# A selective-scan block with a mixture of experts: raw up weights in room of their own, norm statistics ahead of the loop, and a new order of the work

**Profiler page.** How to read it: one execution, slowest core, us unless ns; L and a number is a source line. 1 busy time by engine, 2 the same in 40 slices (tenths; PEclk the granted TensorE clock), 3 DMA queues, 4 the chain that set the end, 5 groups by cost and what they waited for, 6 DMA issues and landing times.

```text
span 410.7 us, 6893 instructions
## 1 busy us (share of the span) xinstructions
PE 337.8 (82%) x2244; PEld 292.7 (71%) x2244; DVE 334.3 (81%) x674; ACT 315.5 (77%) x591; POOL 288.1 (70%) x322
## 2 busy tenths in 40 slices
PE   6756832589998988976789999798899999999992
PEld 6655621459787867755668777587788887999992
DVE  4398823997999999999889999998889999994340
ACT  3796407786997995889679889997799879884853
POOL 4276942993778988679876965987647688738355
PEclk9997755686999999989989999999899999999998
DMA  7196890029540000098200009750000000000000
GB/s 203 51 290 221 271 343 12 0 67 347 203 195 15 3 0 2 9 346 360 113 0 15 1 6 283 308 242 2 2 0 2 1 3 0 27 1 2 27 2 26
DMA packets 16292, 41.07 MB, mean 100 GB/s; under 512 B 1632, under 2 KB 11040, under 8 KB 13568
## 3 DMA queue, kind: packets, MB, share of 16 engines
q1 hardware_dynamic: 16256, 40.63, 28.0%
HBM read 39.32 MB, written 1.31 MB: 99 GB/s over the span
## 4 chain that ended last, share of the span: by engine, by line
PE 23%; POOL 19%; DVE 17%; ACT 15%; issue 11%; DMA 7%; SPq 6%; POOLq 0%; DVEq 0%; ACTq 0%
PE shared L632 12%; DVE da L1028 10%; POOL dbx L1258 6%; PE shared L716 5%; SPq L544 5%; DMA ring<-up_t 3%; POOL dbx L1264 3%; ACT da L828 3%; ACT L828 3%; PE y_ps L624 2%; DMA bc_scratch<-dbl 2%; PE shared L754 2%; DVE ring L1062 2%; POOL ffn_sum L1275 2%; DVE hc L1049 2%
## 5 line engine op out<-in xcount | busy, mean ns | idle before, releaser
L1028 DVE TENSOR_TENSOR_SCAN da<-da,dbx 128x256 f32<-128x256 f32 (+1 forms) x128 | 118.9, 951 | 16.9 <-ACT da L828 16.3
L828 ACT ACTIVATE da<-dt,a_neg 128x256 f32<-128x256 f32 (+1 forms) x192 | 97.2, 541 | 18.6 <-DVE hc L1049 10.9
L624 PE MATMUL y_ps<-ident,hc 128*128 128x128 f32 x512 | 83.9, 296 | 32.9 <-DVE hc L1052 23.3
L624 PEld LDWEIGHTS y_ps<-ident,hc 128*128 128x128 f32 x512 | 64.1, 151 | 50.5 <-DVE hc L1052 27.3
L1264 POOL TENSOR_TENSOR dbx<-u,bc 128x1024 f32<-128x1024 f32 x31 | 73.3, 2368 | 22.2 <-DVE da L1028 12.5
L1258 POOL TENSOR_TENSOR dbx<-u,bc 128x1024 f32<-128x1024 f32 x32 | 76.1, 2379 | 17.7 <-DVE da L1028 17.4
L632 PE MATMUL shared<-x2t_hi,ffn_hi 128*128 128x256 f32 (+1 forms) x216 | 78.2, 362 | 8.9 <-ACT ring L842 4.3
L716 PE MATMUL shared<-down_sb,ring 128*128 128x128 f32 x576 | 72.6, 276 | 3.7 <-DVE ring L1062 2.1
L716 PEld LDWEIGHTS shared<-down_sb,ring 128*128 128x128 f32 x576 | 68.3, 192 | 6.7 <-issue 3.2
L632 PE MATMUL shared<-x2t_hi,ffn_lo 128*128 128x256 f32 (+1 forms) x216 | 71.1, 329 | 0.0
L632 PE MATMUL shared<-x2t_lo,ffn_hi 128*128 128x256 f32 (+1 forms) x216 | 70.9, 328 | 0.0
(11 more groups left out here) (144 smaller groups left out, 488.5 us busy)
## 6 DMA issues: line engine op xcount, KB each, us to landing
bc<-bc_scratch SPq DMA_DIRECT2D x18, 1024.0 KB, 7.7
bc<-bc_scratch SPq DMA_DIRECT2D x24, 512.0 KB, 9.1
bc<-bc_scratch SPq DMA_DIRECT2D x8, 256.0 KB, 4.9
ring<-gate_t SPq DMA_DIRECT2D x1, 1152.0 KB, 10.5
down_sb<-down_t SPq DMA_DIRECT2D x1, 1152.0 KB, 12.4
ring<-up_t SPq DMA_DIRECT2D x1, 1152.0 KB, 13.0
x<-x_in SPq DMA_DIRECT2D x3, 256.0 KB, 4.3
ring<-conv_t SPq DMA_DIRECT2D x1, 512.0 KB, 4.5
```

The costliest lines, as they stand in the source:

```text
L624: final = nc.tensor.matmul(y_ps[:, i * P:(i + 1) * P], hc[:, m % 2, i * P:(i + 1) * P], ident[:], is_transpose=True, start=False, stop=(n ...
L828: final = nc.scalar.activation(da[m % DA_RING][:, i * size:(i + 1) * size], dt[:, rot(s, c), pass_tokens(p)], ACT.Exp, scale=a_neg[:, c, n ...
L1028: final = nc.vector.tensor_tensor_scan(da[m % DA_RING][:, cols_i], da[m % DA_RING][:, cols_i], dbx[:, m // 2 % 2, m % 2, cols_i], carry[:, ...
```

**Starting point.**

- time, median of 3 runs: 415.57 us (412.07 to 419.53)
- the profiled execution's own time: 412.51 us
- span of the profiled execution: 410.7 us
- busy: PE, DVE, ACT, POOL: 337.8, 334.3, 315.5, 288.1 us
- DVE busy from 50 to 65 us: 4.21 us of 15
- ACT busy from 50 to 65 us: 0.70 us of 15
- granted TensorE clock from 50 to 65 us, from 65 to 80 us: 0.57, 0.52 of full speed
- DVE busy from 93 to 365 us: 253.0 us of 272
- DVE busy from 365 us to the end: 18.5 us of 46

**Reference program.**

```python
def mamba(x, W_in, conv_w, conv_b, W_x, W_dt, b_dt, A_log, D_param, W_out):
    xs, z = split(x @ W_in)
    xc = silu(causal_depthwise_conv(xs, conv_w) + conv_b)       # 256 channels, 4 taps
    dbl = xc @ W_x                                              # 64 for dt, 16 for B, 16 for C
    dt = softplus(dbl[..., :64] @ W_dt + b_dt)
    dA = exp(dt[..., None] * -exp(A_log))                       # 256 channels x 16 states
    dBx = (dt * xc)[..., None] * B[:, :, None, :]
    h = dA_t * h + dBx_t                                        # for each token in turn
    y = sum_over_states(h * C) + xc * D_param
    return (y * silu(z)) @ W_out

def ffn(x, router_w, bias, sw_gate, sw_up, sw_down, ew_gate, ew_up, ew_down):
    top_w, top_i = top_2(softmax(x @ router_w.T + bias))
    comb = softmax(top_w) scattered to top_i
    expert_e = (silu(x @ gate_e.T) * (x @ up_e.T)) @ down_e.T
    return shared + sum_e comb[:, e] * expert_e

x = x + layernorm(mamba(layernorm(x)))
x = x + layernorm(ffn(layernorm(x)))
```

**Change tried.** The raw up weights get room of their own: three of their four pieces behind the gates in `ring`, the fourth in `ffn_one`, which is used only later. Both are loaded in a row behind the gates, and the wait in between falls. The mean and variance of the first norm are computed for all sequences ahead of the loop, in larger tiles; only the normalising itself stays in it. The tables of all engines and the order of PSUM banks are new (the last ticks hardly differ, most others do).

```diff
+UP_PART = (SPLITS // 2 - 1) * SPLIT_COLS
...
 PE_TABLE = {
-    "gate0": (-2, -1, 385, 1537, 2786),
-    "dbl": (-170, 1, 577, 1634, 2593),
-    "xn": (-200, -150, 65, 514, 1635),
+    "xn": (-200, -150, 1, 641, 1858),
+    "gate0": (2, 97, 417, 1666, 3041),
+    "dbl": (-170, 3, 577, 1601, 2689),
...
 ACT_TABLE = {
-    "split": (193, 257, 258, 289, 385, 450, 545, 674),
-    "log": (-160, 449, 930, 1953, 2945),
+    "split": (258, 289, 321, 322, 481, 482, 483, 484),
+    "log": (-160, 385, 961, 1985, 2978),
...
 DVE_TABLE = {
-    "stats_a": (-210, -190, -1, 257, 1042),
+    "stats_a": (-210, -190, -1000, -1000, -1000),
...
 POOL_TABLE = {
-    "norm_a": (-1000, -100, 65, 385, 1411),
-    "split": (257, 258, 260, 261, 513, 577, 642, 769),
+    "norm_a": (-1000, -1000, 65, 257, 1857),
+    "split": (321, 322, 323, 385, 513, 577, 642, 706),
...
 SP_TABLE = {
-    "dbl": (-100, 1, 3, 9, 16),
-    "up_w": (2,),
+    "dbl": (-100, 1, 2, 8, 16),
...
-        ffn_raw = flat_work[:, 0:FFNS * D_FF]
+        gate_raw = flat_work[:, 0:FFNS * D_FF]
+        up_raw = flat_work[:, FFNS * D_FF:FFNS * D_FF + UP_PART]
+        up_rest = ffn_one[:].rearrange("p a t d -> p (a t d)")[:, 0:FFNS * D_FF - UP_PART]
...
+        tiles_in = {"a": SEQS * TILES, "b": TILES, "c": TILES, "f": TILES}
...
-            return ffn_hi[:, w, cols_i], ffn_lo[:, w, cols_i], ffn_raw[:, cols_i]
+            raw = (gate_raw[:, cols_i] if w == 0 else up_raw[:, cols_i] if at < UP_PART else up_rest)
+            return ffn_hi[:, w, cols_i], ffn_lo[:, w, cols_i], raw
...
-            def load_ffn(i):
-                sp.dma_start(ffn_raw, (gate_t, up_t)[i].rearrange("d e f -> d (e f)")).then_inc(ld_ffn[i], 16)
+            def load_ffn():
+                up = up_t.rearrange("d e f -> d (e f)")
+                sp.dma_start(gate_raw, gate_t.rearrange("d e f -> d (e f)")).then_inc(ld_ffn[0], 16)
+                sp.dma_start(up_raw, up[:, 0:UP_PART]).then_inc(ld_ffn[1], 16)
+                sp.dma_start(up_rest, up[:, UP_PART:]).then_inc(ld_ffn[1], 16)
...
                         sp.wait_ge(w_in_ready, 3)
-                        load_ffn(0)
+                        load_ffn()
...
-                if SP_TICKS.at("up_w", g) is not None:
-                    sp.wait_ge(ffn_w_ready, SPLITS // 2)
-                    load_ffn(1)
...
-                    act.wait_ge(ld_ffn[2 * i // SPLITS], 16)
+                    act.wait_ge(ld_ffn[2 * i // SPLITS], 32 if 2 * i >= SPLITS else 16)
...
+            def first_stats(k):
+                s = CHUNKS[k][0]
+                dve.wait_ge(ld_first_x if k == 0 else ld_x[s], 16)
+                stats("a", chunk_tiles(k), lambda t: x[:, s, t, :], s * TILES)
...
+                first_stats(2)
                 dve.wait_ge(folded, 1)
                 nc.vector.tensor_copy(w_fold, half_view(y_ps[:])).then_inc(fold_ready, 1)
+                first_stats(3)
+                first_stats(4)
...
+            for k, (s, t0, t1) in enumerate(CHUNKS):
+                if k >= 1:
+                    rstd("a", k, slice(s * TILES + t0, s * TILES + t1))
+                if k == 1:
+                    normalise("a", xn, s, chunk_tiles(k)).then_inc(xn_ready, 1)
             for g in POOL_TICKS.span:
...
                 if (k := POOL_TICKS.at("norm_a", g)) is not None:
-                    rstd("a", k, slice(*CHUNKS[k][1:]))
```

More of the change, by code:

```diff
@@ L49 @@
 SPLIT_COLS = 2 * FFNS * D_FF // SPLITS
+UP_PART = (SPLITS // 2 - 1) * SPLIT_COLS
 STEP = 32
 PE_TABLE = {
-    "gate0": (-2, -1, 385, 1537, 2786),
-    "dbl": (-170, 1, 577, 1634, 2593),
-    "dt0": (-160, 2, 609, 1665, 2753),
-    "xn": (-200, -150, 65, 514, 1635),
[L61 to L65, removed]
@@ L66 @@
-    "out": (513, 1027, 2019, 3044, 3618, 4069),
[14 rows of a table removed]
[L81 to L84, removed]
+    "xn": (-200, -150, 1, 641, 1858),
+    "gate0": (2, 97, 417, 1666, 3041),
@@ new lines @@
+    "dbl": (-170, 3, 577, 1601, 2689),
+    "dt0": (-160, 65, 674, 1633, 2754),
+    "c0a": (-190, -140, 225, 1377, 2019),
+    "c0b": (-1000, -1000, 321, 1473, 2049),
+    "c1a": (-180, -130, 353, 1506, 2498),
+    "c1b": (-1000, -1000, 354, 1537, 2593),
+    "y": (481, 993, 1602, 2017, 2753, 3042, 3555, 4067),
+    "out": (513, 1025, 2018, 3044, 3559, 4069),
[14 rows of a table added]
+    "down": (801, 866, 897, 961, 963, 1026, 1090, 1186, 1281, 1313, 1441, 1505, 1538, 1762, 1889, 1985, 2081, 2177,
+             2338, 2434, 2530, 2722, 2817, 2916, 3045, 3140, 3266, 3361, 3398, 3522, 3558, 3649, 3650, 3778, 3810,
+             3873, 3937, 3970, 4001, 4068, 4070, 4076, 4077, 4078, 4080, 4094, 4096, 4099, 4102, 4104, 4105, 4106,
+             4107, 4108),
@@ L98 @@
-    "x2": (737, 1217, 2273, 3297, 3873, 4078),
-    "exp": (833, 1441, 2401, 3553, 3937, 4089),
[6 rows of a table removed]
[L106 to L109, removed]
+    "conv0": (-190, 97, 641, 1666, 2723),
@@ new lines @@
+    "dbl": (-180, 129, 705, 1697, 2849),
+    "gate0": (193, 194, 737, 1825, 3203),
+    "xn": (-200, -1000, 225, 740, 2049),
+    "abs0": (-170, 257, 741, 1761, 2913),
+    "split": (258, 289, 321, 322, 481, 482, 483, 484),
+    "log": (-160, 385, 961, 1985, 2978),
+    "y": (609, 1092, 1729, 2113, 3041, 3105, 3617, 4071),
+    "conv1": (-1000, -1000, 642, 1667, 2724),
+    "norm_b": (643, 1185, 2178, 3170, 3713, 4074),
[8 rows of a table added]
+    "exp": (833, 1315, 2434, 3393, 3937, 4088),
+    "tanh": (929, 1537, 2529, 3492, 4033, 4091),
@@ L110 @@
+    "move": (930, 993, 994, 1089, 1090, 1153, 1218, 1250, 1379, 1409, 1538, 1633, 1668, 1922, 2017, 2051, 2179,
+             2241, 2465, 2561, 2625, 2850, 2945, 3106, 3169, 3233, 3394, 3489, 3556, 3586, 3682, 3745, 3777, 3905,
+             3938, 3971, 4001, 4068, 4070, 4072, 4073, 4076, 4078, 4079, 4081, 4090, 4093, 4094, 4096, 4097, 4099,
              4100, 4101, 4102),
-    "norm_f": (2242, 2625, 3874, 4079, 4097, 4103),
+    "norm_f": (2050, 2530, 3681, 4083, 4098, 4103),
 }
 DVE_TABLE = {
-    "stats_a": (-210, -190, -1, 257, 1042),
@@ L115 @@
[L115 to L121, removed]
[5 rows of a table removed]
-    "stats_f": (1441, 2465, 3698, 4084, 4095, 4105),
+    "xn": (-200, -1000, 241, 737, 2033),
+    "y": (529, 1041, 1569, 2035, 2561, 3058, 3571, 4082),
@@ L128 @@
+    "stats_b": (577, 1105, 2097, 3105, 3633, 4085),
+    "stats_c": (657, 1153, 2177, 3169, 3697, 4089),
+    "x2": (721, 1233, 2257, 3234, 3763, 4091),
+    "sort": (753, 1265, 2321, 3281, 3809, 4092),
[5 rows of a table added]
+    "sum": (801, 1314, 2418, 3425, 3905, 4097),
+    "stats_f": (1601, 2387, 3569, 4084, 4099, 4104),
+    "stats_a": (-210, -190, -1000, -1000, -1000),
     "first_rest": (-180,),
@@ L146 @@
-    "dt1": (-1000, -1000, 1282, 2113, 3010),
-    "rstd_f": (1601, 2497, 3779, 4037, 4055, 4063),
-    "out": (2306, 2753, 3969, 4050, 4062, 4064),
+    "norm_a": (-1000, -1000, 65, 257, 1857),
+    "split": (321, 322, 323, 385, 513, 577, 642, 706),
+    "dt0": (-1000, 449, 961, 1986, 3009),
+    "router": (514,),
+    "rstd_b": (641, 1154, 2177, 3138, 3713, 4040),
+    "add_b": (643, 1157, 2178, 3140, 3714, 4041),
+    "norm_c": (705, 1217, 2241, 3201, 3716, 4043),
+    "dif": (769, 1281, 2370, 3393, 3842, 4047),
@@ new lines @@
+    "gap": (833, 1410, 2497, 3457, 4033, 4050),
+    "comb": (897, 1537, 2498, 3521, 4034, 4051),
+    "add": (-1000, 1025, 1026, 1153, 1155, 1156, 1282, 1538, 1539, -1000, 1601, 1665, 1793, 1987, 2113, 2114, 2242,
+            2305, -1000, 2690, 2817, 3073, 3137, 3139, 3202, 3265, 3458, -1000, 3522, 3650, 3715, 3843, 3844, 3905,
+            4035, 4036, -1000, 4037, 4038, 4039, 4042, 4044, 4046, 4048, 4052, -1000, 4053, 4054, 4056, 4057, 4059,
+            4060, 4061, 4062),
+    "dt1": (-1000, -1000, 1409, 2369, 3010),
@@ L149 @@
+    "rstd_f": (1985, 2433, 3649, 4045, 4055, 4063),
+    "out": (2243, 2689, 3841, 4049, 4058, 4064),
 }
 SP_TABLE = {
-    "dbl": (-100, 1, 3, 9, 16),
-    "up_w": (2,),
[L153 to L158, removed]
-}
-BANK_OF_TURN = ("0123020132013200132031230123123023020323120312310132023023203203202323232102012020201132132102102021"
-                "0210210202120101320312013201320323213020121301321031021302103213013231321321303212313201231203123102"
-                "1032030123023120123023012310231021023102310312032102130213")
+    "dbl": (-100, 1, 2, 8, 16),
@@ new lines @@
+    "bc0": (-1000, -1000, 3, 9, 17),
+    "bc1": (-1000, -1000, 4, 10, 18),
+    "bc2": (-1000, -1000, 5, 11, 19),
+    "bc3": (-1000, -1000, 6, 12, 20),
+    "bc4": (-1000, -1000, 7, 13, 21),
+    "out": (14, 15, 22, 23, 24, 25),
+}
+BANK_OF_TURN = ("0123020132313200130120120312031203120301031321213032132013023103102133230312031231023132312032032023"
+                "0230232020302302303030123012032032031031322312303102302130231023120312032012301230123021013012031213"
+                "0210231023102301302130130213020130210321032031023103210321")
@@ L176, in __init__ @@
         ticks = [tick for _, tick in self.due]
```

(30 more changed lines are left out.)

**After the run.** Run time went down by 3.9%.

With the change the kernel took 398.02 us (median of 4 runs, 394.98 to 401.63) beside 413.82 us for the kernel before in the same comparison: a ratio of 0.9614, 95% interval 0.9527 to 0.9701, taken over the fast runs of each kernel. The forecast was 402 us, 396 to 408. The profiled execution took 399.01 us with a span of 397.1 us, where before had 412.51 and 410.7.

What follows compares the result with a forecast made beforehand. Around 50 to 66 us no engine was taken as the bound; everything waited for the up weights' transfer. Of 11.5 + 2.0 + 3 x 1.2 = 17.1 us, 13.5 to 14 were counted: 415.6 becomes 402 us, range 396 to 408.

Steps and rivals of the forecast that it cites:

- The wait that was to go, 11.5 and 2.0 us: VectorE's recurrence, stopped from 54.3 to 65.78 us and again at 71.83: the 11.50 us should go nearly whole, plus 2.00 us.
- The landing by 42 us: Up weights issued right behind the gates, at about 29 us: even at the old 13.0 us they land at 42 us.
- The statistics, 3 times 1.2 us: Three sets of norm statistics leave VectorE's loop, one ahead of the first scan, two between later scans: 1.2 us each.
- The new order, "a few microseconds" either way: Rest of the tightly filled loop: the search's new order was expected to give or take a few microseconds.
- 17.1 us could go and 13.5 to 14 were counted: Whole kernel: 11.5 + 2.0 + 3 x 1.2 = 17.1 us could go; 13.5 to 14 us counted as gain.
- its discount: Rest of the loop: part of the shorter statistics was expected to turn into waits for other engines; no separate size.
- The rival, a new stall behind the longer queue: Second chunk's store and broadcast loads delayed 13.0 us, to 52: stall of 7 to 8 us, near 410 us; no separate chance.

**Why the prediction was right, and which of its terms was not.**

**The main cause is the early load of the up weights.** Put alone into the kernel before, with the old order and the old statistics, it took the time from 415.15 to 401.28 us (ratio 0.9679, interval 0.9628 to 0.9731), and in a second comparison from 415.45 to 403.19 us. The whole change took it to 398.02 us in one comparison and 399.91 in another, from 413.82 and 415.45. So the load brings 12.3 to 13.9 of 15.5 to 15.8 us. With the load put back late in the changed kernel, and nothing else, a stop of the recurrence of 11.76 us is back and the kernel takes 407.09 us. The parts do not add up: the new order and the early statistics bring 8.1 us while the load is late, and about 3 once it is early.

**The wait that was to go, 11.5 and 2.0 us: right.** The prediction read that VectorE's scans stop for 11.50 us because ScalarE's decays stand, in its one stream, behind a split that waits for the up weights, and that 2.00 us more follow. Step by step, the changed kernel's lead grows by 11.3 us at step 13 and by 2.1 at step 15; with the load alone it grows by 11.6 and 2.1 there. Those are the terms, within 0.2 us. One reading beside them was loose: the load was said to stand behind the splits of the gates too, but these were done at 45.79 us. What held its issue to 51.28 was SyncE's stream, the ten broadcast loads up to 49.04 us and the load of the down weights up to 51.23.

**The landing by 42 us: right.** The bound took the old 13.0 us from issue to landing. The two parts landed at 38.9 and 41.1 us, and ScalarE split them from 50.45 us on without a wait.

**The statistics, 3 times 1.2 us: nothing by themselves.** The prediction counted most of them as lost to waits for other engines. With the early load in the old order, moving the statistics out of the loop as well gave 402.18 us, beside 401.28 and 403.19 without it, which is no gain that these runs can tell. The trace says why: from 22 to 55 us VectorE waited 5.4 us, where it waited 3.3 with the load alone and 3.0 before. The recurrence there also waits for PE's sums and for the other engines' inputs, so a shorter VectorE stream meets those waits sooner. In the whole change, with the new order, they did show: twelve steps into the recurrence its trace led the kernel before by 5.5 us, of which 2.4 are two sets of statistics and 2.6 are waits that went. A second trace of the changed kernel has 2.4 us of waits there and a lead of 3.2.

**The new order, "a few microseconds" either way: about right, but sized without the statistics.** Beside the early load, the new order with the statistics left in the loop took 403.71 us, the early statistics with the old order 402.18, neither less than the 401.28 of the load alone; both together 398.02 and 399.91. Only together do they add something, about 3 us, and this is the term that the prediction had too small. What ties them is seen in part. In the new order PE transposes the next sequence's tokens right after step 0, and the sums that VectorE needs stand behind that. With the statistics put back the tokens came 1.5 to 2.2 us later, and VectorE stood 3.42 us for PE, where two traces of the changed kernel have 0.15 and 2.35. How much of the 3 us this makes is not settled; the intervals reach 0.4 to 0.9% to each side.

**17.1 us could go and 13.5 to 14 were counted: the size was nearly right, in part by luck.** The 17.1 were the two waits and the three sets of statistics. Measured were 15.8 and 15.5 us. In the traces the changed kernel led by 19.3 us at step 16 and by 12.9 at the last step; in a second execution (401.63 us) by 17.0 and 10.2. In the first, 3.0 us of the loss fall between steps 20 and 24 (11.0 us before, 14.0 after). From 74 to 86 us PE is busy all the time at a granted clock of 0.50, and VectorE waits for it. In the second execution, and with the load put back late and with the statistics put back into the loop, the same four steps ran at 1.00 and took 11.5 us each time. So 2.5 of the 3.0 us go with the half clock and not with the new order. The prediction had no term for such losses; its discount, for waits that take the place of the statistics, happened to cover part of them. The forecast of 402 us came out 4.0 us above 398.02. Of that, 1.8 us are the kernel before, which took 415.57 us in the forecast and 413.82 in the comparison; the other 2.2 are the gain, 15.8 us where 13.6 had been counted. The early load brought 12.3 to 13.9 us, about the 13.5 of its two waits, so what was missing are the 3 us of the statistics and the order together, of which the count had half a microsecond at most.

**The rival, a new stall behind the longer queue: it did not come.** The store of the second chunk's B and C rows now stands behind the up weights in the queue. The broadcast loads that follow it were put off, but by 2.8 us, less than the 5 that the prediction thought likely and far from the 13 of its rival: they began at 41.91 us instead of 39.09. They were needed at step 16, at about 55 us. VectorE's scan there stood 0.45 us, and from 40 to 64 us none of the waits of PE, VectorE, ScalarE and GpSimd was ended by a transfer. The Trainium skill says in "DMA: Bandwidth & Descriptors", section "Queues, rings and completion order", that on each DMA engine the descriptors are consumed in ring order; the trace agrees, in that the store's 32 KB, issued behind the up weights, took 9.9 us to land where it had taken 8.2.

**What to carry to other kernels.**

A transfer that waits for its target's room is worth a look at what else could lend the room: here the last quarter of the weights fits into a buffer that is first written much later, and the load could start 23 us sooner. When an engine with one stream has a long wait for a transfer, look at what stands behind it in the stream; here the decays did, and with them the whole recurrence. Taking short work from VectorE gave nothing where its neighbours paced the same steps, until the order was changed with it.

**What the runs showed of the hardware beyond what was expected.**

The same matmuls of the same order can meet either level of the granted clock. From step 72 to step 73 the kernel before took 4.1 us (214.80 to 218.89) and the load alone 8.0 us (201.54 to 209.56), in a second execution 8.2; their streams are the same there. The view by stretches of the load alone, then of the kernel before:

```profile
199.50:207.50 8.00, 8.00 (x30) 7.04 (x29) 5.00 (x18) 3.68 (x5) 3.62 (x4) 0.50 0.05 17
```

```profile
213.00:221.00 8.00, 7.98 (x50) 6.58 (x49) 7.76 (x26) 7.23 (x10) 4.69 (x7) 1.00 0.05 17
```

PE is full in both, at 0.50 (the 1.2 GHz level) with 30 matmuls in 8 us and at 1.00 (2.4 GHz) with 50. In the 2 us ahead of these windows the level was already the same as in them, with PE busy for 1.58 us in both; in the 6 us ahead of that PE had been busy for 3.95 and 4.43 us, at a mean of 0.72 in both. So 3.9 us of the lead went in one step with no change in the work: what an early change gains can be lost again where the clock is lower under the same work later. Why it fell here and not in the kernel before, these runs do not show. The Trainium skill tells in "TensorE: Matmul & The Clock Gate", section "HAM oscillation — how this bites in real kernels", of a kernel whose matmuls start cold after each wait for a transfer. This trace agrees only in part: the half clock falls on work that follows a stretch in which PE had idled for 2.05 of 6 us, but in the kernel before the same work ran at 1.00 after 1.57 us of idling.
